# Even part of the post convolution: once for a row and its mirrored row, turned by ScalarE, x added by an accumulating DMA

**Profiler page.** The page is one execution under the profiler, slowest core; times in us unless marked ns, Lnnn a source line. Parts: engine busy times, 40 slices in busy tenths (PEclk is TensorE's granted clock), DMA queues, the critical chain, the costliest instruction groups (busy, mean ns, idle before and its releaser), DMA issues.

```text
span 3886.6 us, 57073 instructions
## 1 busy us (share of the span) xinstructions
PE 3552.9 (91%) x20384; PEld 2727.1 (70%) x20384; DVE 2597.8 (67%) x3609; ACT 1870.5 (48%) x2771; POOL 1.3 (0%) x8
## 2 busy tenths in 40 slices
PE   4499999999999999999999999999999999999989
PEld 3368586685967759577685866859677595776848
DVE  5668575775857659575685757857576595766823
ACT  4553635446264453735536354462644537355340
POOL 0000000000000000000000000000000000000000
PEclk8799999999999999999999999999999999999989
DMA  4245655455565555655456554555556556464545
GB/s 131 82 157 187 204 162 189 154 189 196 168 196 162 186 172 168 201 166 182 157 192 195 162 185 162 189 188 172 189 165 189 178 173 197 158 190 158 189 158 173
DMA packets 522013, 677.44 MB, mean 174 GB/s; under 512 B 29536, under 2 KB 422912, under 8 KB 521728
## 3 DMA queue, kind: packets, MB, share of 16 engines
q1 hardware_dynamic: 521728, 673.45, 53.7%
HBM read 404.90 MB, written 268.44 MB: 173 GB/s over the span
## 4 chain that ended last, share of the span: by engine, by line
PE 68%; ACT 12%; issue 9%; DVE 7%; DMA 4%; SPq 0%; ACTq 0%; DVEq 0%
PE pslot L495 53%; PE pslot L698 6%; DVE xr L941 3%; PE pslot L559 3%; PE psmall L683 2%; ACT staged L829 2%; PE pslot L577 2%; ACT pix L809 2%; DMA cols<-rows_to_columns 2%; DMA rows_to_columns<-staged 2%; ACT half_sq L832 1%; ACT padded L729 1%; ACT eh L813 1%; DVE Z L1055 1%; ACT staged L877 1%
## 5 line engine op out<-in xcount | busy, mean ns | idle before, releaser
L941 DVE SCALAR_TENSOR_TENSOR xr<-padded,dw_sb,xr 128x1024 f32<-128x1024 f32 x1024 | 1248.5, 1277 | 0.5
L495 PE MATMUL pslot<-eh,wah 128*128 128x256 f32 x2048 | 603.9, 295 | 0.0
L889 ACT ACTIVATE fxh<-pslot,gate 128x512 fp32r<-128x512 f32 x256 | 161.6, 682 | 916.0 <-PE pslot L698 778.2
L495 PE MATMUL pslot<-el,wah 128*128 128x256 f32 x2048 | 593.1, 290 | 0.0
L495 PE MATMUL pslot<-eh,wal 128*128 128x256 f32 x2048 | 591.9, 289 | 0.0
L928 DVE TENSOR_TENSOR fxl<-xs,fxh 128x1024 fp32r<-128x1024 f32 x256 | 307.8, 1222 | 325.6 <-ACT fxh L724 323.7
L1125 DVE SCALAR_TENSOR_TENSOR xs<-pslot,po_b,xs 128x512 f32<-128x512 f32 x512 | 360.8, 746 | 235.6 <-PE pslot L495 224.5
L495 PE MATMUL pslot<-fxh,wrh 128*128 128x512 f32 x1024 | 422.1, 412 | 42.2 <-DVE fxl L928 22.7
L724 ACT ACTIVATE fxh<-xs 128x1024 fp32r<-128x1024 f32 x256 | 269.3, 1059 | 327.7 <-PE pslot L495 325.7
L495 PE MATMUL pslot<-fxh,pwh 128*128 128x512 f32 x1024 | 408.5, 399 | 2.9 <-DVE fxl L1106 2.8
L495 PE MATMUL pslot<-fxl,wrh 128*128 128x512 f32 x1024 | 408.9, 399 | 0.0
(11 more groups left out here) (111 smaller groups left out, 4853.9 us busy)
## 6 DMA issues: line engine op xcount, KB each, us to landing
xs<-in_x SPq DMA_DIRECT2D x128, 1024.0 KB, 5.7
xs<-in_x SPq DMA_DIRECT2D x512, 256.0 KB, 3.1
out_y<-xs SPq DMA_DIRECT2D x512, 256.0 KB, 2.3
rows_to_columns<-staged SPq DMA_DIRECT2D x256, 256.0 KB, 3.6
cols<-rows_to_columns SPq DMA_DIRECT2D x128, 512.0 KB, 4.3
columns_to_rows<-staged SPq DMA_DIRECT2D x128, 512.0 KB, 3.2
pix<-columns_to_rows SPq DMA_DIRECT2D x128, 512.0 KB, 4.6
staged<-in_reduce_wt SPq DMA_DIRECT2D x1, 512.0 KB, 3.2
```

The lines of the kernel that those rows point to most:

```text
L495: mm = nc.tensor.matmul(dst, w[a], v[c], start=first and n == 0, stop=last and n == 2, skip_group_check=True)
L889: a = nc.scalar.activation(fxh[:, CT * (i % 2) + t, :], pslot[:, k, CH * t:CH * (t + 1)], ACT.Copy, scale=gate[:, t:t + 1])
L941: nc.vector.scalar_tensor_tensor(out=conv_out(t, j), in0=conv_view(t, j, tap), scalar=dw_sb[:, t, tap:tap + 1], in1=conv_out(t, j), op0=AL ...
```

**Timings so far.**

| what | value |
| --- | --- |
| median of the runs | 3889.22 us |
| time of the profiled execution | 3888.37 us |
| span of the profile | 3886.6 us |
| granted TensorE clock, mean | 0.956 |
| TensorE (matmul) busy | 3552.9 us, 91% |
| VectorE busy | 2597.8 us, 67% |
| ScalarE busy | 1870.5 us, 48% |
| GpSimd busy | 1.3 us |
| DMA, mean | 174 GB/s, 53.7% of the 16 engines' span |
| even matmuls, 128x256 | 3 x 2048, mean 289 to 295 ns |
| matmuls of `post_conv`, 128x512 | 3 x 1024, mean 394 to 399 ns |

**Reference program.**

```python
xr = relu(batchnorm(depthwise3x3(conv1x1(x, reduce_w) + reduce_b) + dw_b))   # 256 channels
f = fft2(xr, norm="ortho")
attn = softmax((qn @ qn.T * temperature).real)      # 8 heads of 32 channels, qn = f over its norm
out = ifft2(attn @ f.real, norm="ortho").real       # attention over the real part
g = sigmoid(relu(mean(xr) @ gate_w1.T + gate_b1) @ gate_w2.T + gate_b2)
fwm = ifft2(f * fft2(g * xr)).real
y = conv1x1(concat(out, fwm), post_w) + post_b + x  # 512 channels
```

**Modification.** The blocks are now four rows and their four mirrored rows, which changes the inverse transform's matrix (`inverse_row`) and what is loaded and stored. `post_even` computes the even product of the first half of a block only (and, for block 0, row 32). ScalarE copies it turned (rows and columns backwards) from the slot into the second half of `xs`, and GpSimd issues a DMA that adds x there from HBM; SyncE loads x for the first half (and row 32) only. `post_conv` waits for ScalarE's copy and adds to both halves of the slot; VectorE adds slot, bias and `xs`. The edge product and VectorE's edge adds are gone. W stands one unit pair earlier, and both even products of a block stand before D4 of the next block.

```diff
-SLOT_FREE = ("G", "EDGE", "G2", "PE")
+SLOT_FREE = ("G", "G2", "E0", "E1")
...
 def inverse_row(t, a):
-    return t + 32 * a
+    if a == 0:
+        return t
+    return S // 2 if t == 3 else 61 - t // 4 * 4 + t % 4
...
             order.append(("D3", g - 1))
         if g < 5:
             reduce_next(g + 1)
+        if g == 6:
+            order.append(("W", 0))
     order += [("D2", 7)]
     reduce_next(6)
-    order += [("D3", 6), ("D3", 7), ("W", 0), ("EDGE", 0), ("PE", 0), ("D4", 0)]
+    order += [("D3", 6), ("D3", 7)]
     reduce_next(7)
-    for i in range(NG):
-        order.append(("P0", i))
+    order += [("E0", 0), ("D4", 0), ("E1", 0), ("P0", 0), ("P1", 0), ("D4", 1)]
+    for i in range(1, NG):
+        order += [("E0", i), ("E1", i)]
         if i + 1 < NG:
             order.append(("D4", i + 1))
-        order.append(("P1", i))
+        order += [("P0", i), ("P1", i)]
...
+        ROW_BLOCKS = (((0, 0, 4), (CH // 2, 61, 3), (CH // 2 + 3 * S, S // 2, 1)), ((0, 0, 4), (CH // 2, 61, 4)))
...
             def load_res(b, k, half):
-                for a in range(2):
-                    sp.dma_start(summed(k, half, a), rows(x, b, k, half, a)).then_inc(res_full[half][k % 2], 16)
+                pairs = halves(x, b, k, half, xs[:, k % 2])
+                for n, (src, dst) in enumerate(pairs):
+                    if n != 1:
+                        sp.dma_start(dst, src).then_inc(res_full[half][k % 2], 16)
...
+            def batch(b):
+                for i in range(NCH):
+                    n, row = (3, 61) if i == 0 else (4, 61 - 4 * i)
+                    for half in range(2):
+                        own = slice(2 * half, 2 * half + 2)
+                        pool.wait_ge(even_out, 2 * i + half + 1 + 2 * NCH * b)
+                        pool.dma_start(xs[:, i % 2, own, CH // 2:CH // 2 + S * n], pixels(x, b, S * row, S * n)[:, own],
+                                       accum_op=ALU.add).then_inc(even_in[half][i % 2], 16)
...
-                            split_product(dst[:, 0:CH // 2], w, [v[:, t, 4 * S * i:4 * S * (i + 1)] for v in (eh, el)],
-                                          first=(t == 0), last=False)
-                            top = S * (S // 2 - 4 * i) + S
-                            split_product(dst[:, CH // 2:CH], w, [v[:, t, top:top - CH // 2:-1] for v in (eh, el)],
-                                          first=False, last=False)
+                            mm = split_product(dst[:, 0:CH // 2], w,
+                                               [v[:, t, 4 * S * i:4 * S * (i + 1)] for v in (eh, el)],
+                                               first=(t == 0), last=False)
+                            if i == 0:
+                                mm = split_product(dst[:, CH - S:CH], w,
+                                                   [v[:, t, S * S // 2:S * S // 2 + S] for v in (eh, el)],
+                                                   first=False, last=False)
+                    mm.then_inc(even_mm, 1)
...
                 def post_conv(i, half):
                     k = slot((f"P{half}", i), last)
                     wait_emptied(pe, ("D4", i), b, last)
+                    pe.wait_ge(even_out, 2 * i + half + 1 + 2 * NCH * b)
...
+                        if kind in ("E0", "E1"):
+                            half, n = int(kind[1]), 3 if i == 0 else 4
+                            act.wait_ge(even_mm, 2 * i + half + 1 + 2 * NCH * b)
+                            if i >= 2:
+                                act.wait_ge(stored[half][i % 2], stored_count(i - 2, b))
+                            src = pslot[:, slot((f"P{half}", i), last), :].rearrange("p (m h w) -> p m h w", m=2, w=S)
+                            dst = xs[:, i % 2, 2 * half:2 * half + 2, CH // 2:CH].rearrange("p m (h w) -> p m h w", w=S)
+                            nc.scalar.activation(dst[:, :, 0:n, 1:S], src[:, :, 3:(3 - n if n < 4 else None):-1, S - 1:0:-1], ACT.Copy)
+                            nc.scalar.activation(dst[:, :, 0:n, 0], src[:, :, 3:(3 - n if n < 4 else None):-1, 0],
+                                                 ACT.Copy).then_inc(even_out, 1)
...
-                        dve.wait_ge(res_full[half][i % 2], 32 * (i // 2 + 1) + RES_PER * b)
-                        if i == 0 and half == 0:
-                            dve.wait_ge(edge_out, b + 1)
-                        tiles = slice(2 * half, 2 * half + 2)
-                        low = xs[:, i % 2, tiles, CH // 2:CH:S]
-                        nc.vector.tensor_tensor(low, low, z0[:, tiles, 4 * i:4 * i + 4], ALU.add).then_inc(edge_added, 1)
-                        dve.wait_ge(edge_added, 2 * i + half + 1 + 2 * NCH * b)
+                        dve.wait_ge(res_full[half][i % 2], res_count(i, b))
+                        dve.wait_ge(even_in[half][i % 2], 16 * (i // 2 + 1) + 16 * (NCH // 2) * b)
                         wait(u)
```

More of the change, by code:

```diff
@@ L173, in build @@
         xr = sb("xr", [P, CT, S + 2, S])
-        EW = (S // 2 + 1) * S + 2
+        EW = (S // 2 + 1) * S
         eh = sb("eh", [P, CT, EW], F32R)
@@ L201, in build @@
         im = sb("im", [P, CH])
-        edge = sb("edge", [P, CT, S // 2])
-        z0 = sb("z0", [P, KT, S // 2])
         attn = sb("attn", [P, CT, P])
@@ L280, in build @@
         f_high = sem("f_high")
[L281 to L284, removed]
+        even_mm = sem("even_mm")
+        even_out = sem("even_out")
+        even_in = [[sem(f"even_in{h}{k}") for k in range(2)] for h in range(2)]
         small = sem("small")
@@ L289, in build, with pixels @@
         exp_ready = sem("exp_ready")
+        ROW_BLOCKS = (((0, 0, 4), (CH // 2, 61, 3), (CH // 2 + 3 * S, S // 2, 1)), ((0, 0, 4), (CH // 2, 61, 4)))
+        def pixels(t, b, start, n):
+            return t[b].rearrange("(t p) h w -> p t (h w)", p=P)[:, :, start:start + n]
         def position(u, b, last):
@@ L317, in build @@
         SMALL_STEPS = {}
-        SMALL_NAMES = ["tot", "tsq", "edge0", "edge1", "nmaxed", "rn", "rnt", "rdiag0", "rdiag", "gplus", "gate",
+        SMALL_NAMES = ["tot", "tsq", "nmaxed", "rn", "rnt", "rdiag0", "rdiag", "gplus", "gate",
                        "scores", "nmax", "rsum", "attn"]
-        SMALL_WEIGHTS = [1, 1, 1, 1, 1, 1, 1, 1, 1, 1, 1, 19, 1, 1, 8]
+        SMALL_WEIGHTS = [1, 1, 1, 1, 1, 1, 1, 1, 1, 19, 1, 1, 8]
         at = 0
@@ L333, in e_block, with stored_count, res_count @@
             q = blk % 3
-            return (blk // 3, 1024 * q, 1024) if q < 2 else (blk // 3, 2048, S + 2)
+            return (blk // 3, 1024 * q, 1024) if q < 2 else (blk // 3, 2048, S)
         XS_PER = 16 * (NCH // 2)
-        RES_PER = 32 * (NCH // 2)
+        def stored_count(i, b):
+            return 32 * (i // 2 + 1) + (1 - i % 2) * 16 + (32 * (NCH // 2) + (1 - i % 2) * 16) * b
+        def res_count(i, b):
+            return 16 * (i // 2 + 1) + (1 - i % 2) * 16 + (16 * (NCH // 2) + (1 - i % 2) * 16) * b
         WR_PER = (2 * 16 + 16) * NG // NST
@@ L348, in _ @@
                 sp.dma_start(dst, src).then_inc(consts_in, 16)
-            def pixels(t, b, start, n):
-                return t[b].rearrange("(t p) h w -> p t (h w)", p=P)[:, :, start:start + n]
             def load_x(b, k):
@@ L359, in wait_x_split, with halves @@
                 sp.wait_ge(x_low, 2 * (k + 1) + 2 * NCH * b)
[L362 to L370, removed]
+            def halves(t, b, i, half, own):
+                pairs = []
+                for first, row, n in ROW_BLOCKS[min(i, 1)]:
+                    row = row + (4 if row < S // 2 else -4) * i
+                    pairs.append((pixels(t, b, S * row, S * n)[:, 2 * half:2 * half + 2],
+                                  own[:, 2 * half:2 * half + 2, first:first + S * n]))
+                return pairs
             def load_res(b, k, half):
-                for a in range(2):
-                    sp.dma_start(summed(k, half, a), rows(x, b, k, half, a)).then_inc(res_full[half][k % 2], 16)
+                pairs = halves(x, b, k, half, xs[:, k % 2])
+                for n, (src, dst) in enumerate(pairs):
+                    if n != 1:
+                        sp.dma_start(dst, src).then_inc(res_full[half][k % 2], 16)
             def write_rows(g, b, last):
@@ L452, in batch @@
                         wait_emptied(sp, (f"P{half}", k), b, last)
-                        for a in range(2):
-                            sp.dma_start(rows(out, b, k, half, a),
-                                         summed(k, half, a)).then_inc(stored[half][k % 2], 16)
+                        for dst, src in halves(out, b, k, half, xs[:, k % 2]):
+                            sp.dma_start(dst, src).then_inc(stored[half][k % 2], 16)
                         n = 2 * k + half - 1
@@ L459, in batch @@
                             kb, hb = n // 2, n % 2
-                            sp.wait_ge(stored[hb][kb % 2], 32 * (kb // 2 + 1) + RES_PER * b)
+                            sp.wait_ge(stored[hb][kb % 2], stored_count(kb, b))
```

(13 more changed lines are left out.)

**Effect.** Change in run time: +4.0%.

The changed kernel takes 4042.41 us (median of 4 runs, 4039.39 to 4049.95) against 3887.53 us before: a ratio of 1.0404, 95% interval 1.0384 to 1.0425. It is slower by 155 us, 9.7 us for each of the 16 images.

The account below looks back on a forecast made before the run. VectorE was to become the post convolution's bound. Fifteen images at about 4 us each, 60 us, plus about 20 us for the last: 3889 - 80 = 3809 us; predicted 3810 us, range 3700 to 3915.

Parts of the forecast that it names:

- 80 us were forecast: Whole kernel: 60 us from 15 images and about 20 us from the last, 3889 to 3809 us.
- the sum: Whole kernel: 15 images at about 4 us each, 60 us, plus about 20 us for the last image.
- TensorE loses half the even matmuls, 3 us a pair, and VectorE becomes the bound with about 11.2 us of work.: Post convolution, pair of units: TensorE loses about 3 us and needs only 10.2 us; VectorE's 11.2 us of work bounds it.
- VectorE waits about 1.3 us for D4, so a pair takes 12.5 us.: Post convolution pair: D4 stands behind an even product whose slot VectorE must empty; about 1.3 us wait, 12.5 us a pair.
- That is 0.7 us less than a pair before.: Post convolution pair, add to add: 12.5 us estimated after the change, 0.7 us less than the 13.15 us before.
- The 13.15 us: Pair of units in the post convolution before the change, add to add, 1980.11 to 1993.26, taken as the base.
- 4 us: Each of the 15 images other than the last: about 4 us gained, 60 us together.
- The first pair has a new gap of some 6 us, which eats the gain of the others.: First pair of an image: second even product waits for D4 behind eight convolution steps; some 6 us of gap.
- The first add comes 2 to 5 us earlier, since D4 waits for its data.: Start of the post convolution: D4 began hardly after its data landed, so the first add moves only 2 to 5 us.
- The last image gives about 20 us.: Last image, with no convolution steps to hold it: about 20 us gained.
- The accumulating DMA has about 7 us and should make it; 10 us would be the way to slower.: Between ScalarE's copy and VectorE's add: about 7 us; at 10 us, pairs about 15 us, kernel near 4100 us; slower 0.23.

**Why the prediction was wrong.**

The main cause of the 155 us: the changed order puts the second even product of a block, and behind it the next block's inverse transform (D4), in front of a slot that VectorE has still to empty. TensorE idles 2.17 us there, in most pairs its granted clock falls from 1.00 to 0.50, and VectorE, which now is the bound, waits for D4. With D4 put ahead of that product again the kernel took 3907.6 us instead of 4042.4. Matmuls without a use in that wait, with the order left as it was, took it to 3929.5 us: 113 us are the clock. The second cause is the accumulating DMA: without it (x is then not added in the mirrored rows) the kernel took 3972.9 us, 70 us less. 113 and 70 are more than the 155 us of the loss; with the useless matmuls and without the DMA it took 3870.6 us, 17 us less than before, where 80 us were forecast. So two costs that the sum did not hold ate more than the gain, and the gain itself was forecast too large. No run that computes the whole result was faster than the kernel before; the best, with D4 moved, took 3907.6 us.

Point by point:

- *TensorE loses half the even matmuls, 3 us a pair, and VectorE becomes the bound with about 11.2 us of work.* Right. The trace after has VectorE busy for 11.3 us of a pair, and with D4 moved the undisturbed pairs took 11.13 us, VectorE busy throughout.
- *VectorE waits about 1.3 us for D4, so a pair takes 12.5 us.* This is the step that failed. It holds only with the second even product (E1) and D4 at full clock. Where the clock stayed the pair took 12.68 us and the wait was 1.28 us; but four of the six pairs after the first took 14.2 to 15.3 us, at a mean clock of 0.78 to 0.89. With the wait filled, pairs of 12.68 and 12.70 us came back at clock 1.00. By the prediction's own figures TensorE has 10.2 us of work in a pair of 12.5 us; its idle time was given no price. The Trainium skill, "TensorE: Matmul & The Clock Gate" (Part 1: The HAM clock gate), says that the clock is released by activity and falls back to half when the engine idles. By that rule filling the idle time should bring the clock back, and the run with useless matmuls agrees: 0.954 over the run instead of 0.915. But the same gap of 2.17 us was followed by a low clock in one pair and by full clock in the next.
- *That is 0.7 us less than a pair before.* Wrong for two of the six pairs after the first. The 13.15 us hold for the other four; the second and third pairs took 11.71 and 11.80 us before, and VectorE waited only 0.21 us in the two, so it was the bound there already. Six pairs of 12.5 us save 1.1 us on an image, not 4 us.
- *The first pair has a new gap of some 6 us, which eats the gain of the others.* Right in kind, too small: VectorE waited 7.48 us there, and the pair took 22.6 us against 14.1 us, 8.5 us more. Here too the low clock has a part: with the wait filled the pair took 20.7 us.
- *The first add comes 2 to 5 us earlier, since D4 waits for its data.* Right in kind and slightly more: TensorE waited 4.07 us for that DMA, and the stretch from the last D3 to the first add went from 28.6 to 22.9 us, 5.7 us less.
- *The last image gives about 20 us.* Wrong, and here the accumulating DMA is the cause. From its first add to its last took 97.75 us before and 95.97 us after, with VectorE waiting for that DMA in five of eight pairs. Without the DMA the same stretch took 78.33 us at clock 1.00, 19.4 us less than before; with the useless matmuls and the DMA left in it took 93.58 us.
- *The accumulating DMA has about 7 us and should make it; 10 us would be the way to slower.* Neither. From issue to landing it took 4.6 us (median), where a plain load of the same 256 KB took 3.1 us before. In the middle pairs that is in time. It is late where ScalarE's copy is late (behind the next image's relu and squares, 1.1 us of wait), at the end of an image, and in the last image. At an image's end the second DMA began 7.8 us after the first, once that had landed; with four times the space for descriptors it began 1.5 us after it. That space alone gave 47 of the 70 us (3995.2 us). The Trainium skill, "DMA: Bandwidth & Descriptors" (Anatomy of one DMA — SWDGE (gpsimd) path), fits a software DMA with 2.0 us and bytes over 436e3, which makes 2.6 us as an estimate for 256 KB; the 4.6 us measured here for an accumulating one are above it, and the measurement decides.

Not settled: why the same idle time brings the clock down in some pairs and not in others; and how fast the change would be with the order mended and the space for descriptors enlarged together, which was not run. The run with D4 moved and no DMA, 3823.2 us, leaves out a transfer, so its 64 us below the time before are no gain to be had as they stand.

**What to carry to other kernels.**

Work taken from the engine that is always busy is worth only what the next engine leaves: of 3 us in a pair, here 2 us in the pairs of 13.15 us and 0.6 us in the shortest ones. So look at every pair of a stage before one is taken for all. The order in which the rest waits for shared slots can cost more than that. Before an idle gap is put into a stretch where TensorE had none, price the matmuls behind the gap at the low clock as well, above all when another engine waits for them. And when a DMA is moved to GpSimd, look at when the second of two is issued, not only at how long one takes.

**What the runs showed of the hardware.**

- Useless matmuls in an idle gap of about 2 us made the kernel 113 us faster (4042.4 to 3929.5 us), with the mean granted clock up from 0.915 to 0.954.
- With 1024 for the descriptor space, GpSimd issued the last accumulating DMA of 256 KB of an image 7.79 us after the one before, at 2110.87 us, when VectorE's add that waited for that one had begun (2110.73 us); with 4096, 1.46 us after it. GpSimd's idle time ahead of such DMAs with no other engine to account for it fell from 440.8 to 6.6 us in the whole run. GpSimd spends 1.2 us on the issue of each.
- VectorE was not slowed by GpSimd's 256 DMA issues: its convolution step took 1277 ns in the mean before and after, its add 746 and 745 ns.
